# A fused loop of three layers: ScalarE's copy of the expert sum before the next features, the combination's second half two experts later

## What was changed

`m_y` goes from the end of slot 2's list to its front; `c_sum`'s second half goes from the end of slot 8's list to the end of slot 10's. The steps themselves are the same.

```diff
         ((1, "feat", 0), (0, "scan", 1), (0, "weight", 1), (-1, "comb_in", 2)),
-        ((1, "feat", 1), (0, "scan", 2), (0, "weight", 2), (-2, "m_y", 0)),
+        ((-2, "m_y", 0), (1, "feat", 1), (0, "scan", 2), (0, "weight", 2)),
         ((0, "ymm", 0), (0, "scan", 3), (0, "weight", 3)),
...
-        ((0, "out", 0), (1, "table", 0), (1, "one_plus", 0), (1, "table", 1), (1, "conv", 2), (1, "dt", 1), (1, "conv", 3),
-         (2, "c_sum", 1)),
+        ((0, "out", 0), (1, "table", 0), (1, "one_plus", 0), (1, "table", 1), (1, "conv", 2), (1, "dt", 1), (1, "conv", 3)),
         ((0, "post", 0),),
-        ((0, "post", 1), (1, "silu", 0)),
+        ((0, "post", 1), (1, "silu", 0), (2, "c_sum", 1)),
```

## The program it belongs to

```python
x = x + _layernorm(attention(_layernorm(x)))          # 16 heads, causal
x = x + _layernorm(moe_0(_layernorm(x)))              # top 2 of 16 experts, and shared ones
x = x + _layernorm(state_space(_layernorm(x)))        # convolution, scan over the rows, gate, projection
x = x + _layernorm(moe_1(_layernorm(x)))              # top 8 of 16 experts, and shared ones

# moe_0, its combination: y = sum over the row's two experts of w_e * expert_e(t), + shared(t)
# moe_1
g = jnp.einsum('th,ehi->eti', h, Wg)
u = jnp.einsum('th,ehi->eti', h, Wu)
eo = jnp.einsum('eti,eih->eth', jax.nn.silu(g) * u, Wd)
routed = jnp.einsum('eth,te->th', eo, comb)
return shared + routed
```

## Where the time went without the edit

| | |
|---|---|
| median of 3 runs | 2264.89 us (2263.42 to 2267.68) |
| profiled execution | 2262.32 us, its span 2260.5 us |
| PE busy | 2044.2 us, 90% |
| DVE busy | 1316.9 us, 58% |
| ACT busy | 740.8 us, 33% |
| POOL busy | 306.3 us, 14% |
| mean granted clock | 0.944 |

### Its profile

One profiled execution on the slowest core, in us unless ns is written; L12 is line 12 of the kernel. 1 busy time (PEld: TensorE's weight loads), 2 busy tenths in 40 slices (PEclk: granted clock), 3 DMA queues, 4 the chain that ended last, 5 costly groups with the idle time before them and its releaser, 6 DMA issues.

```text
span 2260.5 us, 34928 instructions
## 1 busy us (share of the span) xinstructions
PE 2044.2 (90%) x10162; PEld 1455.7 (64%) x10211; DVE 1316.9 (58%) x3916; ACT 740.8 (33%) x1495; POOL 306.3 (14%) x459
## 2 busy tenths in 40 slices
PE   7999999997689888885579999999999999999998
PEld 3544454443667655553367887778777787777887
DVE  3565655553533222223667777777777777777653
ACT  1233323332234322322433443334333343333321
POOL 1000000001055333333000010011100011000000
PEclk7899989988599999998779999999999999999999
DMA  9800000000022222223111101111011110111100
GB/s 347 159 1 0 0 0 0 0 0 1 0 81 93 76 77 77 74 77 143 66 52 52 57 6 56 56 52 56 5 56 56 52 45 16 56 56 38 43 20 32
DMA packets 75462, 120.74 MB, mean 53 GB/s; under 512 B 18420, under 2 KB 59508, under 8 KB 74868
## 3 DMA queue, kind: packets, MB, share of 16 engines
q1 hardware_dynamic: 68468, 100.93, 14.1%
q0 software_dynamic: 6912, 18.92, 2.3%
HBM read 81.73 MB, written 38.08 MB: 53 GB/s over the span
## 4 chain that ended last, share of the span: by engine, by line
PE 77%; DVE 9%; issue 6%; DMA 4%; ACT 3%; POOL 1%; SPq 0%; DVEq 0%; POOLq 0%; ACTq 0%
PE bank L184 20%; PE bank L193 10%; PE bank L1146 5%; PE bank L1175 5%; DMA moe_rows<-sorted_in 3%; PE bank L561 3%; PE bank L1185 3%; PE bank L617 2%; PE bank L1624 2%; PE bank L1108 2%; DVE conv L1845 2%; PE bank L579 2%; PE bank L637 2%; PE bank L524 2%; PE bank L1212 2%
## 5 line engine op out<-in xcount | busy, mean ns | idle before, releaser
L184 PE MATMUL bank<-moe_xT,up_w 128*128 128x256 f32 x2304 | 552.3, 383 | 0.0
L184 PEld LDWEIGHTS bank<-moe_xT,up_w 128*128 128x128 f32 x2304 | 433.9, 190 | 69.7 <-issue 11.4
L193 PE MATMUL bank<-down_w,moe_hT 128*128 128x256 f32 x1152 | 306.5, 389 | 34.0 <-ACT moe_y L230 18.4
L227 ACT ACTIVATE moe_silu<-bank 128x256 f32<-128x256 f32 x288 | 110.7, 384 | 636.2 <-PE bank L184 636.2
L193 PEld LDWEIGHTS bank<-down_w,moe_hT 128*128 128x128 f32 x1152 | 203.9, 190 | 74.2 <-issue 28.8
L1325 DVE TENSOR_REDUCE q_slots<-bank 128x4 f32<-128x1024 f32 (+1 forms) x96 | 116.3, 1221 | 124.9 <-PE bank L1146 124.9
L1251 ACT ACTIVATE probs<-bank 128x1024 f32<-128x1024 f32 x96 | 98.4, 1025 | 201.8 <-PE bank L1175 201.8
L617 PE MATMUL bank<-up_w,moe_xT 128*128 x320 | 114.5, 481 | 25.9 <-issue 25.3
L1146 PE MATMUL bank<-kT,qT 16*128 16x256 f32 (+1 forms) x1024 | 124.9, 376 | 0.0
L1866 DVE TENSOR_TENSOR_SCAN m<-bank,delta 128x256 f32<-128x256 f32 x128 | 86.6, 676 | 61.8 <-PE bank L1663 60.5
L824 DVE TENSOR_TENSOR moe_h<-moe_silu,bank 128x176 f32<-128x176 f32 x80 | 27.0, 337 | 152.6 <-ACT moe_silu L696 149.9
(11 more groups left out here) (293 smaller groups left out, 3226.9 us busy)
## 6 DMA issues: line engine op xcount, KB each, us to landing
up_w<-comb_rows SPq DMA_DIRECT2D x32, 768.0 KB, 5.2
comb_got<-results SPq DMA_DIRECT2D x16, 768.0 KB, 7.8
moe_rows<-sorted_in SPq DMA_DIRECT2D x80, 128.5 KB
sorted_in<-zero SPq DMA_DIRECT2D x10, 1024.0 KB, 10.3
down_w<-comb_rows SPq DMA_DIRECT2D x16, 512.0 KB, 7.6
up_w<-in_up SPq DMA_DIRECT2D x2, 3168.0 KB, 14.5
up_w<-in_up SPq DMA_DIRECT2D x2, 2304.0 KB, 13.0
results<-moe_y SPq DMA_DIRECT2D x32, 128.0 KB
```

Source lines behind the costliest of these rows:

```text
L184: last = mm(k.bank[:, UP_BANK + i % 3, half * S:(half + 1) * S], m.w_up[:, c, at + half * m.inter:at + (half + 1) * m.inter], m.xT[:, par, ...
L193: last = mm(k.bank[:, SUM_BANK, j * D:(j + 1) * D], m.hT[:, i % 3, j * P:(j + 1) * P], m.w_down[:, m.expert(i), :], start=(i == 0 and j == ...
L227: nc.scalar.activation(m.silu[:, i % 3, :], k.bank[:, UP_BANK + i % 3, 0:S], ACT.Silu).then_inc(m.silu_ready, 1)
```

## Measured

| | before | after |
|---|---|---|
| median | 2264.15 us (6 runs, 2260.88 to 2269.0) | 2230.24 us (6 runs, 2227.1 to 2240.2) |
| profiled execution, its span | 2262.32 us, 2260.5 us | 2228.31 us, 2226.6 us |
| first b/c/dt matmul (L1609) | 1072.54 us | 1068.47 us |
| L1609 of period t = 1 to that of period t = 14 | 923.83 us | 894.11 us |
| one period of the loop | 71.08 us | 68.82 us |

The account below looks back on a forecast made before the run. TensorE was taken to set the fused loop's time. The sum was 2264.9 - 16 (copy) - 11 (combination's half) = 2238 us, or 2249 if the second part is given back; predicted 2239 us, range 2232 to 2252.

Parts of the forecast that it names:

- the fused loop goes by TensorE, which waits at two places: Fused loop, 960 us window: TensorE waits only at down product L193, 17.3 us for ScalarE's copy and 14.6 us for VectorE's hT.
- the copy fits under the feature matmuls and helps in 13 periods: Slot 2: the 0.59 us sum copy fits ScalarE's 1.34 us idle, ending the down product's wait; 13 x 1.24 = 16 us.
- the combination's gain is capped by the normalized rows: Normalized rows hardly come earlier than 1560.02, transposes start at 1560.96: at most 0.94 us gained, taken as 0.9 x 12 = 11 us.
- TensorE waits first at the transposes: After the combination's move, TensorE gains at most 0.94 us before waiting at the transposes that read the normalized rows.
- The strongest way to the other side: 2.1 us behind post delay hT and m_norm; TensorE loses 12 x 2 = 24 us against 16, near 2273 us; slower had 0.04.

## Looking back

### Why the prediction was too small

The main cause of the measured outcome: in 13 periods of the fused loop TensorE no longer stands at two down products, and that takes 29.7 us out of the loop (923.83 to 894.11 us from the b/c/dt matmul of period 1 to that of period 14). ScalarE's copy of the finished sum ahead of the second features brings 19.4 us of it and the later second half of the combination 10.3 us: with the copy moved alone the kernel took 2244.04 us, with the combination's half moved alone 2251.81 us, against 2263.03 us for the kernel before beside them.

- **That the fused loop goes by TensorE, which waits at two places: right.** Both waits left the trace (17.3 and 14.6 us before; 1.0 us after), TensorE's busy time stayed at 2044 to 2046 us, and from 1200 us to 2130 us the granted clock was full (1.00) in both.
- **That the copy fits under the feature matmuls and helps in 13 periods: right in mechanism, too small in size.** The term was 13 x 1.24 = 16 us, the mean length of the listed wait times the periods. Measured with the copy alone it is 19.4 us, 1.49 us each. A listed wait begins at the end that the profile gives to the matmul before it. Without the wait the next group starts 0.17 us before that end (1.72 us after a group of 1.89 us has begun), and what follows the down product starts another 0.08 us sooner. The Trainium skill, Perfetto Trace Analysis, "Tensor Engine Instruction (MATMUL, LD_WEIGHTS)", says that the profiler estimates a matmul's end and does not observe it; by that sentence a gap on TensorE is measured from a modelled point. This trace agrees, with its 0.17 us of overlap.
- **That the combination's gain is capped by the normalized rows: right, and its size close in part by luck.** The term was at most 0.94 us at the transposes, taken as 0.9 x 12 = 11 us. Measured alone it is 10.3 us: 1.48 us won at slot 10, 0.72 us given back in slots 12 and 13, so 0.76 us in each of 13 periods. The stretch in which the waits were counted began behind the first of the 13 (slot 10 of period 1, at 1197 us), so a size too large met a count too small. The rows start 17.52 us after the output projection begins, 17.54 us before the change: VectorE gained nothing by then. With the combination's half put behind these rows (2225.32 us against 2262.08) they started 15.45 us after it and the 0.72 us were back at slot 13, so it was this work ahead of them that held them.
- **That TensorE waits first at the transposes: not so.** It loses 0.28 us already at slot 12's down product, whose hT the prediction did not look at. This changes the sum little: with the half at the end of slot 11 that delay was gone, a wait of 0.23 us appeared at the transposes of slot 13, and the period was 0.25 us shorter.
- **The strongest way to the other side, in which the later half delays the next hT and the normalized rows and TensorE waits 2 us more a period: it did not happen.** The two delays exist, at 0.28 and 0.27 us.
- **The sum and the range: here it failed.** The prediction said 27 us and 2239 us, with 2232 as the lower end; the median was 2230.24 us, 33.9 us below before. The step that was mis-sized is "the wait of 17.3 / 14 = 1.24 us should vanish", taken as the whole gain: 16 us, and 19.4 measured. The other term was 11 us, and 10.3 measured. This error alone would have stayed in the range: with 29.7 us in place of 27 the time is 2264.9 - 29.7 = 2235 us. The median of before used for the sum was 0.7 us high (2264.15 over six runs), and 4.2 us of the difference between the medians are not explained by the loop's periods. In the profiled executions such an amount (4.1 us) lies ahead of the loop, in instructions that no part of the change touches, and did not come again in the changed kernel's second profile. The range had 7 us below its centre for both, the error of the terms and the spread of a part that the sum left out, and that was too little. The interval of the ratio holds 29.7 us (1 - 29.7 / 2264 = 0.9869), and the fastest executions on record of the two kernels, 2257.28 and 2226.79 us, differ by 30.5 us, so the measured time doesn't contradict the loop's account. But in both sets of runs the medians differ by 4 to 5 us more than the loop's 29.7 (33.9 and 34.8 us), and whether that is only the spread stays open.

### What to carry to other kernels

An engine walks its list in order: a short piece of work that frees a buffer for the bottleneck belongs ahead of a piece that has to wait for the same bottleneck anyway. When work is taken from in front of one consumer, look for the next thing that the bottleneck takes from that engine, and ask whether the work still stands ahead of it: here half of the gain (0.72 of 1.48 us) was lost again two to three slots later, and all but 0.16 us of it was recovered by putting the piece behind that product. A repeated wait in a stream of matmuls is worth more than its listed length; take the change of the start-to-start distance from a place of the same kind that does not wait.

### What the runs showed of the hardware

A wait of 1.25 us on TensorE cost 1.49 to 1.50 us, and one of 1.21 us cost 1.48 us: a pause costs about 0.25 us beyond what is listed. Part of it shows at the weight loads: in before the loads of the waiting down product start at 1517.85, 0.03 us ahead of their matmuls, while those of the slot before start 0.21 us ahead (1511.41 and 1511.62).

Pauses of 0.27 and 0.28 us were not among the matmuls' waits in the list, and one of 0.40 us (slot 13, with the combination's half at the end of slot 11) was listed as 0.23: counted from the end that the profile gives to the group before they are 0.11, 0.12 and 0.23 us. The rows of the weight loads list the one at slot 12, as 0.4 us. Their size was seen only by laying the starts of one period beside those of the other kernel's.

From t = 1 to t = 14 the loop took the same time within 0.03 us in two executions of each kernel, at a granted clock of 1.00, while the part of the program ahead of it varied by 5.3 us over eight. There the clock is not always full: in the stretch from 320 to 620 us its mean was 0.82 to 0.85. The mean of that stretch does not order the eight (the latest to reach the loop, at 1073.77 us, had 0.85), but one fall in it does part them: with the clock still full the eight matmuls of the last output projection took 1.99 us, with it at 0.50 3.78 us, and the whole passage 23.59 or 25.84 us. In whole executions of the kernel before the time goes with the clock too: of 34 beside the experiments, the 7 with a mean granted clock of at most 0.941 took 2267.2 to 2277.7 us, the 27 with 0.943 or more 2257.3 to 2264.4 us. One execution of the changed kernel, 2240.2 us at 0.946, does not fit that; what makes the clock fall earlier in one execution than in another was not tested.
